# The last chunk of a split-precision down projection holds its 64 features twice, as stacked hi and lo weights

## The edit

The sixth chunk now covers only the features 640 to 703, held twice: its 128 rows are these 64 features and the same 64 again. In the weights the upper 64 rows of wdHi's last chunk stay hi and the lower 64 are overwritten with lo; wdLo's last chunk holds hi above (copied from wdHi) and zero below. So one pass of htHi against wdHi gives hi by hi and hi by lo, and one pass of htLo against wdLo gives lo by hi: two passes for three. To have h doubled in the same way, `h_scale` writes columns 0 to 639 in place and the last 64 columns twice into a new buffer, in a second GpSimd instruction with broadcast operands. The weights of that chunk are doubled once by GpSimd before their transposes, and three set-up instructions replace two memsets.

```diff
-    KD = [0, 128, 256, 384, 512, 576]
-    TWICE = KD[-2] + P - KD[-1]
+    KD = [0, 128, 256, 384, 512, 640]
+    REST = FF - KD[-1]
@@ GpSimd, set-up (w_scale, and after it)
+                if at >= WG_ROWS * H:
+                    half = (at - WG_ROWS * H) // FF
+                    pool.wait_ge(s_wq, k + 1)
+                    nc.gpsimd.tensor_copy(wTwice[:, half, :].rearrange("p (b k) -> p b k", b=2),
+                                          wM[:, at + n - REST:at + n].unsqueeze(1).to_broadcast([P, 2, REST])
+                                          ).then_inc(s_wtwice, 1)
...
-            nc.gpsimd.memset(as_f32(wdHi[0:TWICE, NKD - 1, :]), 0.0)
-            nc.gpsimd.memset(as_f32(wdLo[0:TWICE, NKD - 1, :]), 0.0).then_inc(s_wzero, 1)
+            nc.gpsimd.tensor_copy(wdHi[REST:P, NKD - 1, :], as_f32(wdLo[REST:P, NKD - 1, :])).then_inc(s_wzero, 1)
+            nc.gpsimd.tensor_copy(wdLo[0:REST, NKD - 1, :], as_f32(wdHi[0:REST, NKD - 1, :])).then_inc(s_wzero, 1)
+            pool.wait_ge(s_wzero, 2)
+            nc.gpsimd.memset(as_f32(wdLo[REST:P, NKD - 1, :]), 0.0).then_inc(s_wzero, 1)
+            pool.wait_ge(s_wzero, 3)
@@ GpSimd, every tile
             def h_scale(h, m):
                 pool.wait_ge(s_gh, done(h, m))
-                nc.gpsimd.tensor_tensor(blocks(hq[:, m % 2, :]), blocks(hq[:, m % 2, :]),
-                                        each_block(hSc[:, m % 4, :], FB), ALU.mult).then_inc(s_qh, 1)
+                nc.gpsimd.tensor_tensor(blocks(hq[:, m % 2, 0:KD[-1]]), blocks(hq[:, m % 2, 0:KD[-1]]),
+                                        each_block(hSc[:, m % 4, 0:KD[-1] // BLOCK], KD[-1] // BLOCK), ALU.mult)
+                nb = REST // BLOCK
+                nc.gpsimd.tensor_tensor(hTail[:, m % 2, :].rearrange("p (a b k) -> p a b k", a=2, k=BLOCK),
+                                        blocks(hq[:, m % 2, KD[-1]:FF]).unsqueeze(1).to_broadcast([P, 2, nb, BLOCK]),
+                                        each_block(hSc[:, m % 4, FB - nb:], nb).unsqueeze(1).to_broadcast([P, 2, nb, BLOCK]),
+                                        ALU.mult).then_inc(s_qh, 1)
@@ TensorE, every tile
                 for q, row in enumerate(KD):
-                    ins = nc.tensor.transpose(ht[:, q * P:(q + 1) * P], hq[:, m % 2, row:row + P], ident[:, :])
+                    rows = hq[:, m % 2, row:row + P] if q < NKD - 1 else hTail[:, m % 2, :]
+                    ins = nc.tensor.transpose(ht[:, q * P:(q + 1) * P], rows, ident[:, :])
...
                 split_products(db, [((htHi[:, m % 2, q, :], htLo[:, m % 2, q, :]), (wdHi[:, q, :], wdLo[:, q, :]))
-                                    for q in range(NKD)]).then_inc(s_dn, 1)
+                                    for q in range(NKD - 1)], last=False)
+                nc.tensor.matmul(db, htHi[:, m % 2, NKD - 1, :], wdHi[:, NKD - 1, :], start=False, stop=False)
+                nc.tensor.matmul(db, htLo[:, m % 2, NKD - 1, :], wdLo[:, NKD - 1, :], start=False,
+                                 stop=True).then_inc(s_dn, 1)
```

More of the change, by code:

```diff
@@ L147, in ssm_fp4_ffn @@
         wAm = sb("wAm", [P, 3, W_COLS // BLOCK])
+        wTwice = sb("wTwice", [P, KH, P])
         used = [0]
@@ L158, in ssm_fp4_ffn @@
         hq = view(2 * FF).rearrange("p (b k) -> p b k", b=2)
+        hTail = view(2 * P).rearrange("p (b k) -> p b k", b=2)
         silu = view(2 * FF).rearrange("p (b k) -> p b k", b=2)
@@ L219, in ssm_fp4_ffn @@
         s_xt = sem("s_xt"); s_xtc = sem("s_xtc")
-        s_loc = sem("s_loc"); s_last = sem("s_last"); s_wzero = sem("s_wzero")
+        s_loc = sem("s_loc"); s_last = sem("s_last"); s_wzero = sem("s_wzero"); s_wtwice = sem("s_wtwice")
         s_link = [sem("s_link0"), sem("s_link1")]; s_linkc = [sem("s_linkc0"), sem("s_linkc1")]
@@ L931, in w_transposes @@
                         at = WG_ROWS * H + k * FF + row
-                        ins = nc.tensor.transpose(to[:, q * P:(q + 1) * P], wM[:, at:at + P], ident[:, :])
+                        if row + P <= FF:
+                            ins = nc.tensor.transpose(to[:, q * P:(q + 1) * P], wM[:, at:at + P], ident[:, :])
+                            continue
+                        pe.wait_ge(s_wtwice, k + 1)
+                        ins = nc.tensor.transpose(to[:, q * P:(q + 1) * P], wTwice[:, k, :], ident[:, :])
                 ins.then_inc(s_wt, 1)
@@ L1003, in _, with split_products @@
             pe.wait_ge(s_cstack, 48)
-            def split_products(to, terms, first=True):
+            def split_products(to, terms, first=True, last=True):
                 passes = [(l, r) for (lh, ll), (rh, rl) in terms for l, r in ((lh, rh), (lh, rl), (ll, rh))]
                 for q, (l, r) in enumerate(passes):
-                    ins = nc.tensor.matmul(to, l, r, start=(first and q == 0), stop=(q == len(passes) - 1))
+                    ins = nc.tensor.matmul(to, l, r, start=(first and q == 0), stop=(last and q == len(passes) - 1))
                 return ins
@@ L1068, in ffn_down @@
                 if isinstance(tile, int) and tile == 0:
-                    pe.wait_ge(s_wzero, 1)
+                    pe.wait_ge(s_wzero, 3)
                 split_products(db, [((htHi[:, m % 2, q, :], htLo[:, m % 2, q, :]), (wdHi[:, q, :], wdLo[:, q, :]))
-                                    for q in range(NKD)]).then_inc(s_dn, 1)
+                                    for q in range(NKD - 1)], last=False)
+                nc.tensor.matmul(db, htHi[:, m % 2, NKD - 1, :], wdHi[:, NKD - 1, :], start=False, stop=False)
+                nc.tensor.matmul(db, htLo[:, m % 2, NKD - 1, :], wdLo[:, NKD - 1, :], start=False,
+                                 stop=True).then_inc(s_dn, 1)
             chunk_states(BATCH - 1, FILL_STATES[-1])
```

## The program it belongs to

```python
def fp4_linear(x, w):                 # blockwise FP4: q = grid(|x|/scale) * sign * scale
    xq = fp4_quant_dequant(x)
    wq = fp4_quant_dequant(w)
    return jnp.einsum('bsk,nk->bsn', xq, wq)

gate = fp4_linear(x, w_gate)          # x: (4, 2048, 256); w_gate, w_up: (704, 256)
y = fp4_linear(x, w_up)
h = jax.nn.silu(gate) * y
return fp4_linear(h, w_down)          # w_down: (256, 704)
```

## The kernel as it stood

| | before |
|---|---|
| device time, median of 3 runs | 611.5 us (610.8 to 612.59) |
| profiled execution: its own time / its span | 613.03 us / 611.2 us |
| mean granted TensorE clock | 0.975 of full speed |
| busy share of the span: TensorE, VectorE, ScalarE, GpSimd | 95%, 84%, 77%, 76% |
| share of the chain that ended last: TensorE | 92% |

### One profiled run, no edit

One profiled execution on the slowest core, in us unless ns is written; L12 is line 12 of the kernel. 1 busy time (PEld: TensorE's weight loads), 2 busy tenths in 40 slices (PEclk: granted clock), 3 DMA queues, 4 the chain that ended last, 5 costly groups with the idle time before them and its releaser, 6 DMA issues.

```text
span 611.2 us, 12675 instructions
## 1 busy us (share of the span) xinstructions
PE 579.6 (95%) x3705; PEld 521.4 (85%) x3705; DVE 514.5 (84%) x1226; ACT 472.2 (77%) x1422; POOL 466.2 (76%) x604
## 2 busy tenths in 40 slices
PE   5999966899999999999999999999999999999984
PEld 4777855799999999999999999999999999999874
DVE  2695115999999999999999999999999999999971
ACT  3445327778888888888888888888888888888763
POOL 1461126988888888888898888888888888888642
PEclk9999966999999999999999999999999999999997
DMA  6734021111112112111111111111111111100001
GB/s 235 291 109 137 22 57 40 47 40 38 56 56 56 56 56 56 56 55 55 55 55 55 55 54 54 52 53 52 55 55 55 54 55 55 54 27 17 19 20 41
DMA packets 46171, 38.32 MB, mean 63 GB/s; under 512 B 6912, under 2 KB 44864, under 8 KB 45120
## 3 DMA queue, kind: packets, MB, share of 16 engines
q1 hardware_dynamic: 46144, 37.99, 20.5%
HBM read 19.50 MB, written 8.39 MB: 46 GB/s over the span
## 4 chain that ended last, share of the span: by engine, by line
PE 92%; ACT 3%; DVE 2%; issue 1%; POOL 1%; DMA 1%; POOLq 0%; ACTq 0%
PE gu L1009 40%; PE turned L1009 22%; PE yb L1009 7%; PE turned L1062 7%; PE gu L941 3%; PE turned L941 2%; PE turned L1030 2%; PE yb L915 2%; PE gu L915 2%; PE yb L1020 1%; DMA scratch<-in_L_attn_x_dram 1%; PE turned L977 1%; ACT xT L528 1%; ACT htHi L630 0%; PE grid L968 0%
## 5 line engine op out<-in xcount | busy, mean ns | idle before, releaser
L1009 PE MATMUL gu<-wguHi,xtHi 128*128 128x512 f32 (+1 forms) x384 | 150.8, 393 | 2.1 <-DVE xtLo L802 2.0
L1009 PE MATMUL gu<-wguLo,xtHi 128*128 128x512 f32 (+1 forms) x384 | 145.4, 379 | 0.0
L1009 PE MATMUL gu<-wguHi,xtLo 128*128 128x512 f32 (+1 forms) x384 | 145.2, 378 | 0.0
L480 POOL TENSOR_TENSOR scratch<-scratch 128x704 f32<-128x704 f32 x64 | 92.3, 1442 | 34.9 <-DVE scratch L823 34.9
L1009 PE MATMUL turned<-wdHi,htHi 128*128 128x256 f32 x384 | 110.4, 287 | 3.8 <-DVE htLo L838 3.8
L1009 PE MATMUL turned<-wdHi,htLo 128*128 128x256 f32 x384 | 109.8, 286 | 0.0
L1009 PE MATMUL turned<-wdLo,htHi 128*128 128x256 f32 x384 | 108.9, 284 | 0.0
L485 POOL TENSOR_TENSOR scratch<-scratch 128x704 f32<-128x704 f32 x64 | 88.9, 1388 | 9.5 <-DVE scratch L833 9.4
L630 ACT CAST htHi<-turned 128x768 fp32r<-128x768 f32 x64 | 51.3, 802 | 42.1 <-PE turned L1062 42.1
L1009 PEld LDWEIGHTS gu<-wguHi,xtHi 128*128 128x128 f32 x384 | 72.9, 190 | 12.1 <-DVE xtLo L802 2.8
L1009 PEld LDWEIGHTS gu<-wguHi,xtLo 128*128 128x128 f32 x384 | 72.4, 189 | 11.4
(11 more groups left out here) (171 smaller groups left out, 1560.5 us busy)
## 6 DMA issues: line engine op xcount, KB each, us to landing
scratch<-in_L_attn_x_dram SPq DMA_DIRECT2D x8, 1024.0 KB, 5.2
xtTile<-xT SPq DMA_DIRECT2D x64, 128.0 KB, 2.3
scratch<-in_L_attn_x_dram SPq DMA_DIRECT2D x64, 128.0 KB, 2.4
out_dram<-scratch SPq DMA_DIRECT2D x64, 128.0 KB, 1.9
stTile<-statesHi SPq DMA_DIRECT2D x128, 8.0 KB, 1.7
stTile<-statesLo SPq DMA_DIRECT2D x64, 8.0 KB, 1.7
scratch<-in_L_ffn_w_down_dram SPq DMA_DIRECT2D x1, 704.0 KB, 7.5
scratch<-in_L_ffn_w_up_dram SPq DMA_DIRECT2D x1, 640.0 KB, 6.0
```

The lines of the kernel that those rows point to most:

```text
L480: nc.gpsimd.tensor_tensor(blocks(hx[:, m % 2, :]), blocks(hx[:, m % 2, :]), each_block(hRc[:, m % 4, :], FB), ALU.mult).then_inc(s_xnh, 1)
L1009: ins = nc.tensor.matmul(to, l, r, start=(first and q == 0), stop=(q == len(passes) - 1))
```

## A guess before measuring

The prediction took TensorE to bound the stretch the change touches. From 611.5 us it took off 7.7 us for the removed passes and added 0.2 us of room, giving 604.0 us, between 602.8 and 606.5 us.

## Timing with the edit

The edit saved 1.1% of the run time.

| | before | after |
|---|---|---|
| device time, median (4 runs each) | 611.86 us (610.8 to 612.59) | 605.28 us (604.59 to 605.7) |
| ratio to before, 95% interval | | 0.9893 (0.9875 to 0.9911) |
| profiled execution: its own time / its span | 613.03 / 611.2 us | 605.7 / 603.9 us |
| busy share: TensorE, VectorE, ScalarE, GpSimd | 95%, 84%, 77%, 76% | 95%, 85%, 78%, 82% |

The kernel is 6.6 us (1.07%) faster by the medians; the two profiled spans differ by 7.3 us.

The account below looks back on a forecast made before the run.

Parts of the forecast that it names:

- A pass is worth 0.12 us: Down projection on TensorE: 18 passes take 2.16 us on the chain, 0.12 us a pass; the change removes one per tile.
- 64 tiles give it, 7.7 us, all on the path: Whole tile loop: 64 x 0.12 = 7.7 us saved, all on the path that sets the end; period falls to 7.62 us.
- GpSimd's scaling in two pieces costs 0.29 us more: GpSimd's scaling per tile: 640 and 128 columns estimated at 1.28 + 0.40 = 1.68 us, against 1.39 us for 704 columns.
- It fits behind TensorE: Scaling before the transposes: some 0.7 us spare takes 0.29 plus 0.12 us; GpSimd and VectorE stay behind TensorE, though closely.
- the forecast's terms: Gap from scaling to transposes: some 0.7 us spare after a 0.24 us weight load, to absorb 0.29 plus 0.12 us.
- GpSimd was put at 7.22 of 7.62 us a tile: GpSimd's busy time per tile: 6.93 us before, 7.22 of the new 7.62 us period after, still behind TensorE.
- Slower, at 642 us, if the doubled instruction costs as much as the whole scaling: Doubled broadcast GpSimd instruction costing 1.39 us: GpSimd bounds at 8.21 us a tile; chance of slower by over 0.3%: 0.05.

## Looking back

### Why the prediction was right

The main cause of the measured outcome: TensorE bounds the steady stretch, and one of its 18 passes per tile is gone. With an 18th pass put back alone the kernel took 612.88 us, 1.0009 of the kernel before. From VectorE's addition of the first tile's result to that of the 58th, 57 steady tiles, it took 440.78 us, against 440.80 before and 432.84 with 17 passes.

- **A pass is worth 0.12 us.** Right, with a little more on top. The down projection went from 2.160 to 2.043 us (means of 38 and 39 tiles), 0.117 us. The period went from 7.733 to 7.595 us, 0.138 us: the other 0.02 us came from TensorE's passes of the up and gate products (from their 512-column to their 384-column part 1.49 us before, about 1.48 after). With the 18th pass put back they took 1.49 us again; why they run a little closer with 17 is open. The Trainium skill ("TensorE: Matmul & The Clock Gate", section "Wait — 56ns, not 53.3ns?") puts the start-to-start time of back-to-back matmuls, measured there with bf16, at columns over 2.4 GHz and 2.5 ns more, which gives an estimate of 109 ns for 256 columns. The float32r passes here, with the granted clock at 1.00, take 120 ns each on average and 117 ns for the one taken away, and the measurement decides.
- **64 tiles give it, 7.7 us, all on the path.** Right in the sum, partly by luck. Only 57 tiles gave it, and at 0.117 us they would have given 6.7 us; the 0.02 us a tile that the forecast did not have made it 440.80 - 432.84 = 7.96 us. Ahead of the first tile's addition nothing changed (121.74 and 121.75 us). In the last tiles the pipeline runs dry and other engines, VectorE first, lead: the chain that ended last leaves TensorE at 556.6 of 603.9 us for most of the rest, and before only at 585.9 of 611.2 us. In this pair of profiles 0.65 us were given back there. The scaling in two pieces costs 0.3 us of the four tiles after the 58th (28.57 to 28.60 us in three traces, against 28.25 to 28.28 in three with one piece), and in the tile before the last the transposes wait 1.52 us for it, against 1.27. TensorE's clock adds to it: it had fallen from 1.00 to 0.50 ahead of the last tile's transposes in the changed kernel, which took 1.51 us for six, and with the scaling in one piece they took 0.85 to 0.87 us. How large the loss is on the whole is not settled: after the 58th tile one and the same kernel, that with the scaling in one piece, took 48.50 and 47.53 us in two profiles, and on a second occasion the changed kernel was faster than the kernel before by 8.0 us (604.78 against 612.79 us), not 6.6. The forecast of 604.0 us, a gain of 7.5 us, lies between.
- **GpSimd's scaling in two pieces costs 0.29 us more.** Right: 1.279 + 0.402 - 1.388 = 0.293 us. The 128-column instruction, with broadcast operands of four dimensions, took the 0.40 us that its columns had been put at.
- **It fits behind TensorE.** Right in the steady tiles: with the scaling in one instruction again the 57 tiles took 432.82 us, 0.02 us less. The scaling ends 0.38 us ahead of the transposes' first weight load, where the forecast's terms left about 0.3 us. GpSimd was put at 7.22 of 7.62 us a tile, 0.40 us to spare. By its records it is busy for 0.969 of 7.595 us, 7.36 us, and up to 0.18 us of that, by which the record of a one-column power grew, is a wait for VectorE: 0.23 to 0.41 us to spare.
- **That room can't be filled to the brim.** With the 128-column instruction issued a second time, 0.36 us from its start to the next, the period went to 7.85 us and the kernel to 621.16 us: GpSimd waited for nothing any more and was the bound. From 7.36 us of busy time 0.36 us more would have made 7.72 us. The second of the two equal instructions took 0.54 us in place of 0.36, and the power behind them 0.76 us with no wait left in it, where the two other powers of a tile take 0.52. Why is open. The Trainium skill says to time GpSimd's instructions "by the start-to-start spacing of consecutive instructions" and not by the reported duration ("Perfetto Trace Analysis", GPSIMD Engine Instruction). These traces agree: the 128-column instruction has 0.40 us by its record and 0.36 us by its spacing.
- **Slower, at 642 us, if the doubled instruction costs as much as the whole scaling.** It did not: 0.402 us, not 1.39. But the mechanism is real, as the 621.16 us with that instruction twice show.

### What to carry to other kernels

Where one engine is busy for the whole of a steady loop, an instruction taken from it is worth its start-to-start pitch times the iterations, less what the last iterations give back, where another engine leads and the added work lies on the path. Work that is moved to a second engine for that is free only up to that engine's room. Read the room from its waits, a wait inside a record included, and test it by adding a known instruction until the period moves: an added instruction can cost that engine more than its own time. Here one more 0.40 us instruction a tile undid the gain twice over (621 us against 605).

### What was not expected of the hardware

The same 128-column GpSimd instruction took 0.402 us by its record as the only one behind the 640-column scaling, and when issued twice 0.397 us the first and 0.580 us the second time, 0.36 and 0.54 us on the chain. The power behind the pair takes some 0.2 us more than the other powers without a wait. VectorE's 256-column operation took 0.63 to 0.66 us, in place of 0.42, in the tiles where it ran beside nearly the whole of one such GpSimd instruction, and 0.54 us on average beside the pair. What either engine does in that time, and whether one holds up the other, no run here shows.
